# Block weights as a scalar operand of the attention normalisation, one instruction for each key block

### Which function is being tuned?

```python
def proj_blocks(x, W):
    h = (x @ W.T).reshape(B, S, NUM_HEADS, HEAD_DIM).transpose(0, 2, 1, 3)
    return h.reshape(B, NUM_HEADS, nb, BLOCK, HEAD_DIM)
...
scores = jnp.einsum('bhpqd,bhpkd->bhpqk', qg, kg) * scale
attn = jax.nn.softmax(scores, axis=-1)
ob = jnp.einsum('bhpqk,bhpkd->bhpqd', attn, vg)
acc = jax.ops.segment_sum(ob.transpose(2, 0, 1, 3, 4), rows, num_segments=nb)
...
x = x + _L0_xattn_ref(_layernorm(x, axis=-1), ctx_1024, ctx_1024, L0_xattn_Wq, L0_xattn_Wk, L0_xattn_Wv, L0_xattn_Wo)
x = x + _L0_ffn_ref(_layernorm(x, axis=-1), L0_ffn_gate_w, L0_ffn_w1, L0_ffn_w2)
```

### Which lines change?

The small product of the reciprocals with the block weights (step 1 of the norm) goes. The large product becomes two scalar_tensor_tensor instructions, one for each key block: the sums in PSUM, times a column of the weights as a per-partition scalar, times the reciprocals. Both write the same buffer as before, and the second one sets the semaphore. The norm has two steps instead of three; the last one keeps its place between the two instructions that write the negated maxima.

```diff
                     if step == 0:
                         dve.wait_ge(pv_done, u + 1)
                         nc.vector.reciprocal(r, po[:, :, :, D]).then_inc(dchain, 1)
-                    elif step == 1:
-                        dve.wait_ge(dchain, u * 2 + 1)
-                        nc.vector.tensor_tensor(r, r, wcoef[:, :].unsqueeze(1).broadcast_to([P, HH, 2]), ALU.mult)\
-                            .then_inc(dchain, 1)
                     else:
-                        dve.wait_ge(dchain, u * 2 + 2)
+                        dve.wait_ge(dchain, u + 1)
                         if un.o >= 1:
                             dve.wait_ge(normed, u)
-                        nc.vector.tensor_tensor(t, po[:, :, :, 0:D], r.unsqueeze(3).broadcast_to([P, HH, 2, D]),
-                                                ALU.mult).then_inc(weighed, 1)
+                        for k in range(2):
+                            last = nc.vector.scalar_tensor_tensor(t[:, :, k, :], po[:, :, k, 0:D], wcoef[:, k:k + 1],
+                                                                  r[:, :, k:k + 1].broadcast_to([P, HH, D]),
+                                                                  ALU.mult, ALU.mult)
+                        last.then_inc(weighed, 1)
...
                     if nx.exists():
                         maximum(nx, 1)
-                    if done.exists():
-                        norm(done, 1)
...
                     if done.exists():
-                        norm(done, 2)
+                        norm(done, 1)
```

### Where does the old version spend its time?

How to read it: one execution, slowest core, us unless ns; L and a number is a source line. 1 busy time by engine, 2 the same in 40 slices (tenths; PEclk the granted TensorE clock), 3 DMA queues, 4 the chain that set the end, 5 groups by cost and what they waited for, 6 DMA issues and landing times. The chain is left out here.

```text
span 1029.0 us, 27961 instructions
## 1 busy us (share of the span) xinstructions
PE 763.6 (74%) x9833; PEld 647.3 (63%) x9834; DVE 713.3 (69%) x1647; ACT 501.7 (49%) x816; POOL 402.6 (39%) x398
## 2 busy tenths in 40 slices
PE   1487755777777777744354999999999999999930
PEld 1254434666666555634322889898898989898930
DVE  5489867999999999977785545454544544454538
ACT  1577736877777777735484333333333333333300
POOL 0222205756566656653202334343433434343310
PEclk7599987988888999865587999999999999999975
DMA  9578863322222222202200111111111111111139
GB/s 303 187 249 288 287 208 81 71 59 60 57 56 60 62 56 60 46 4 94 71 0 16 38 47 49 39 46 41 46 41 41 42 41 45 41 48 38 37 122 368
DMA packets 114077, 91.20 MB, mean 89 GB/s; under 512 B 57485, under 2 KB 103567, under 8 KB 114032
## 3 DMA queue, kind: packets, MB, share of 16 engines
q1 hardware_dynamic: 107216, 72.91, 23.2%
q0 software_dynamic: 6816, 17.71, 5.3%
HBM read 60.96 MB, written 30.54 MB: 89 GB/s over the span
## 5 line engine op out<-in xcount | busy, mean ns | idle before, releaser
L1444 ACT ACTIVATE phase_region<-bank,zero,s_pre 128x512 f32<-128x512 f32 x142 | 110.4, 778 | 260.1 <-PE bank L1386 260.1
L1408 PE MATMUL bank<-expert_weights,phase_region 128*128 x1704 | 207.2, 281 | 0.0
L1386 PE MATMUL bank<-phase_region,expert_weights 128*128 128x128 f16 x3408 | 205.3, 220 | 1.9 <-ACT phase_region L1438 1.9
L1386 PEld LDWEIGHTS bank<-phase_region,expert_weights 128*128 x3408 | 199.1, 99 | 4.3 <-issue 2.3
L1408 PEld LDWEIGHTS bank<-expert_weights,phase_region 128*128 128x128 f16 x1704 | 168.3, 101 | 23.5
L1467 DVE TENSOR_SCALAR phase_region<-phase_region,s_hid 128x512 f16<-128x512 f32 x142 | 71.7, 505 | 136.9 <-ACT phase_region L1444 136.5
L1336 POOL DMA_INDIRECT expert_out<-beside_region,attn_weights x71 | 71.9, 1013 | 201.0 <-DVE beside_region L1455 192.3
L725 POOL TENSOR_TENSOR phase_region<-phase_region 128x1024 f16<-128x1024 f32 x64 | 136.4, 2131 | 7.7 <-ACT phase_region L845 7.6
L1469 DVE SCALAR_TENSOR_TENSOR phase_region<-phase_region,s_hid 128x512 f16<-128x512 f32 x142 | 106.6, 751 | 5.1
L887 PE MATMUL bank<-phase_region 128*128 128x128 f16 x512 | 81.9, 241 | 30.9 <-ACT beside_region L838 28.8
L826 ACT ACTIVATE phase_region<-bank,pbias,s_attn 128x512 f32<-128x512 f32 x128 | 97.4, 762 | 3.3 <-POOL phase_region L725 1.7
(11 more groups left out here) (188 smaller groups left out, 1173.3 us busy)
## 6 DMA issues: line engine op xcount, KB each, us to landing
expert_weights<-in_L_ffn_w_dram SPq DMA_DIRECT2D x16, 1024.0 KB, 6.5
qk_split<-beside_region SPq DMA_DIRECT2D x64, 128.0 KB
phase_region<-qk_split SPq DMA_DIRECT2D x64, 128.0 KB, 2.3
expert_weights<-expert_out SPq DMA_DIRECT2D x8, 1024.0 KB, 13.2
v_split<-beside_region SPq DMA_DIRECT2D x8, 544.0 KB, 4.8
beside_region<-v_split SPq DMA_DIRECT2D x64, 68.0 KB, 2.3
expert_weights<-in_ctx_dram SPq DMA_DIRECT2D x4, 1024.0 KB, 10.8
residual<-in_x_dram SPq DMA_DIRECT2D x4, 1024.0 KB, 11.9
```

Of the source, the lines that this page charges most:

```text
L1386: last = nc.tensor.matmul(psb[tile.par * NQ + q][:, (f % SQ) * SLOTS:(f % SQ + 1) * SLOTS], w1_tile(e, a, c, f), xT[:, tile.par, 2 * s + c ...
L1408: last = nc.tensor.matmul(psb[4 + tile.par][:, 0:E], hid[:, tile.par, s, f, :], w2_tile(e, a, f), start=(n == 0), stop=(n == len(OUTPUT_TE ...
L1444: nc.scalar.activation(gel[:, q], psb[tile.par * NQ + q][:, :], ACT.Gelu, bias=zero1[:, :], scale=s_pre[:, :]).then_inc(gel_done, 1)
```

### How fast was the old version?

| | |
|---|---|
| median of 3 runs | 1029.84 us (1027.36 to 1031.35) |
| profiled execution, its time | 1030.81 us |
| its span | 1029.0 us |
| VectorE (DVE) busy over the span | 713.3 us |
| ScalarE (ACT) busy | 501.7 us |
| TensorE (PE) busy | 763.6 us |
| GpSimd (POOL) busy | 402.6 us |

### What was expected?

VectorE was taken as the limit in the attention units; 0.45 us saved less 0.07 us lost, net 0.38 us a pair, times about 31 pairs gave 12 us off: 1017 us, range 1008 to 1027.

### Faster or slower?

Run time went up by 0.65%.

The changed kernel takes 1035.36 us (median of 6 runs, 1034.4 to 1038.18), the kernel before 1029.35 us (6 runs, 1027.36 to 1031.35). The ratio is 1.0065, 95% interval [1.0046, 1.0083]: 6 us slower. The profiled execution has a span of 1033.6 us. The attention units carry it: from the first to the last reciprocal of the norm (L743 in both) the time is 276.4 us before (174.8 to 451.2) and 281.9 us after (173.9 to 455.8), 5.5 us more.

What follows compares the result with a forecast made beforehand.

Steps and rivals of the forecast that it cites:

- The step that failed: Attention units with the long wait: negation and halves no longer wait, L793 is held instead; 0.45 us saved a pair.
- The cost of the halves: Units without the long wait: two halves, 0.26 us each, replace the large product's 0.34 us step.
- What the removal gives back in the units without a wait: Units without the long wait: 0.11 us of the small product goes; with the halves' cost, 0.07 us is lost.
- The sum: Two attention units together: 0.45 us saved in one, 0.07 us lost in the other; net 0.38 us a pair.
- The way to the other side: GpSimd's add and L725 precede L758 in every unit: 1.7 us more a pair, about 1070 us; slower 0.09.

### Why was the prediction wrong?

The main cause of the outcome: VectorE's wait for GpSimd's subtraction of 1024 elements (L725), which had stood at the small product of reciprocals and weights, moved nearly whole to the negation of the maxima, the very next instruction. Before, the small product took 1.21 us in every other unit and 0.15 us in the rest; after, the negation takes 1.00 to 1.09 us in every other unit and 0.17 us in the rest, and its mean rose from 168 to 632 ns. It ends with the subtraction to within 0.04 us. So the wait gave back little, and the split of the large product into two instructions cost more than the removed one had really held. Taking the small product out and putting nothing in its place gave 4.6 us; splitting the large one and keeping the small one cost 12.4 us; the change does both, and took 1035.36 us against 1029.35, 6 us more.

Point by point. A "stretch" is here the time from the start of a unit's second maximum to the start of what follows its second negated part; it holds all that the change touches. Its times are means over the units between 230 and 430 us, 21 to 23 of each kind.

- That VectorE is the limit in the attention units was right: it was busy 50.00 of 50 us before and 49.44 after, and 5.5 of the 6 us lost are in these units.
- That the 690 ns of the small product was mostly a wait for GpSimd's subtraction, and would move and not vanish, was right. Removing it alone gave 4.6 us and not the 44 us that 690 ns in 64 units would be.
- The step that failed is where the wait goes. The prediction let the negation and the two halves run in the shadow of the subtraction (beside it, in time that VectorE would have waited anyway), and put the wait only at the next instruction with two SBUF operands: 0.45 us saved in every pair of units. The negation, with its one tensor operand, was taken as free. It isn't: it stands ahead of the halves and is held itself. In the units with the wait the stretch takes 2.21 us before and 2.27 us after: 0.06 us lost, where the prediction had 0.45 us saved. The trace of the kernel before seemed to show the negation free, with a median of 174 ns, but there the small product stood just in front of it and had already taken the wait. This was a selected sample. The same trace held the counter-example, at the start of the units, where no norm was yet to be done and no small product stood in front (VectorE, then GpSimd):

```profile
170.04 1.49 DVE L787 TENSOR_SCALAR beside_region<-beside_region 128x16 f16<-128x16 f32 x1
```

```profile
169.37 2.12 POOL L725 TENSOR_TENSOR phase_region<-phase_region 128x1024 f16<-128x1024 f32 x1 [7.58 <-ACT phase_region L845]
```

  A 16-element negation of 0.17 us took 1.49 us beside the subtraction, until 171.53; the subtraction ended at 171.49. The summary of this one line (durations in ns: min/median/max) would have raised the question:

```profile
L787 DVE TENSOR_SCALAR beside_region<-beside_region x64: 159/174/1485, 162.1 to 439.3; 128x16 f16<-128x16 f32 x64
```

- The cost of the halves was sized rightly: 0.26 us each was the estimate, and they hold VectorE 0.52 us together, against 0.34 us for the single product. What the removal gives back in the units without a wait was sized too high: the prediction took off the small product's step of 0.11 us, but with the product removed and nothing in its place the stretch takes 1.23 us there, against 1.24 us before. The negation, which needs the maximum's result, begins 0.04 us after the maximum's end (319.74, 319.78), where the small product had begun 0.07 us before that end (308.44, 308.51). So the change makes the stretch 1.37 us in these units, 0.12 us more, where the prediction had 0.07 us. With the 0.06 us of the other units that is 0.18 us a pair, or 5.6 us in 31 pairs, of the 6 us measured.
- The sum came close for the mechanism that it assumed, in part by luck. With the negation written in a form that also sums its output, so that it isn't held, the same change took 1015.24 us, ratio 0.9864 [0.9841, 0.9888] to the kernel before; the prediction had 1017. A pair of units takes 8.67 us there and 9.10 us before, 0.43 us less, where the sum had 0.38. But the units with the wait gained 0.59 us in the stretch and not 0.45, and the others lost 0.11 us and not 0.07. With the plain negation, but the halves ahead of it, it took 1020.0 us, ratio 0.9929 [0.9901, 0.9956]. The 20 us between the first of these kernels and the change are nearly all the shadow that the prediction had counted on: the negation and the halves hold VectorE 0.61 us (319.78 to 320.39 in the changed kernel), which is 19 us in 31 pairs. In the second, GpSimd also runs at another time against VectorE, and how much of its 15 us comes from that is not shown.
- The way to the other side that was named (GpSimd getting in before the large subtraction of the expert weights in every unit, about 1070 us) did not occur. In the timeline after, that subtraction is short in one unit (0.74 us) and long in the next (2.44 us), as before.

Why the plain negation is held: the Trainium skill (SBUF — State Buffer, "Who interferes with whom") lists tensor_scalar among the VectorE operations that can enter a mode that takes the port pair shared with GpSimd, "not the form that also writes out its accumulator". Both parts of this sentence agree with the runs here: 1.09 us for the plain form beside the subtraction, 0.17 us for the form with the sum. The runs show that the form decides; that a shared port pair is what is waited for is taken from the page. The same section says that a VectorE instruction with at most one SBUF input, outside those modes, does not contend; the halves, with one tensor operand in PSUM and one in SBUF, took 0.60 us for both beside the subtraction (315.70, with the negation in its other form) and 0.60 us without it (319.86, in the changed kernel).

### What carries over to other kernels?

When an instruction that you remove is long because it waits for something shared, ask which instruction becomes the first to wait, and count as gain only the work that then stands ahead of that one. An instruction that always follows a waiting one looks free in the trace; judge it by its maximum, or by the places where it stands without its neighbour. Instructions that are not held (here, the halves, which read PSUM) belong ahead of the ones that are: moving the same two instructions ahead of the negation took 15 us off the changed kernel. And an instruction can fill a delay that is there without it: in the units without a wait, removing the small product gave 0.01 us and not its step of 0.11 us, as the negation had to wait for the maximum's result anyway.

### What did the runs show of the hardware that was not expected?

- An instruction of 16 elements with a single tensor operand, SBUF to SBUF, is held for the rest of a GpSimd subtraction: up to 1.79 us against 0.17 us (in the changed kernel, from 170.31 to 172.10; the subtraction ended at 172.07). The form with a sum, on the same operands, is not, and its second record lasts 0.08 us.
- It goes both ways. With the halves ahead of the negation, GpSimd's subtraction took 2.66 us and not 2.12 us in every other unit, beside the 0.75 us subtraction of the expert weights, which had begun before it (312.88 against 312.96 us). The kernel before shows the same on GpSimd's addition: 0.99 us in place of 0.46 us, when it starts at 300.06 beside the subtraction of the expert weights that began at 299.98 and takes 0.75 us. It is so in 22 of the 44 additions between 230 and 430 us.
